# Second expert stage on sorted, padded tiles of 128 tokens, two experts per token

### Which function is being tuned?

```python
def _L0_ffn_ref(x, Wr, br, W1, b1, W2, b2):      # M, E, K = 512, 8, 2
    flat = x.reshape(-1, h)
    logits = flat @ Wr + br
    probs = jax.nn.softmax(logits, axis=-1)
    vals, idx = jax.lax.top_k(probs, K)
    w = vals / (jnp.sum(vals, axis=-1, keepdims=True) + EPS)
    for e in range(E):
        we = jnp.sum(w * (idx == e), axis=-1)
        hmid = jax.nn.gelu(flat @ W1[e] + b1[e], approximate=False)
        y = hmid @ W2[e] + b2[e]
        out_acc = out_acc + we[:, None] * y
        weight_acc = weight_acc + we
    out = out_acc / (weight_acc[:, None] + EPS)
...
x = x + 0.5 * _L0_ffn_ref(_layernorm(x), ...)
x = x + _L0_attn_ref(_layernorm(x), ...)          # 16 heads, key 16, value 64, softmax over the queries
x = x + 0.5 * _L0_ffn_ref(_layernorm(x), ...)
```

### What does the change do?

The first expert stage and attention stay. The second expert stage is replaced. Each half (1024 tokens, one batch entry) is routed by itself. A token's two picks get slots in eight lists, one per expert, each padded to a multiple of 128, so that 2 x 8 + 8 - 1 = 23 tiles of 128 slots always suffice, 46 in all. Ranks inside the lists come from products of the 0/1 selection with a triangular and an all-ones matrix. GpSimd writes each token's normalised row and its home index to its slots in DRAM by 16 indirect transfers per half. The rows come back in quads of four tiles. Per tile, TensorE transposes the input, makes the first layer as one plain fp32 product (tokens as the stationary side, 512 hidden columns moving, the raw weights addressed by the tile's expert number from a register), transposes the Gelu output in four pieces, and makes the second layer as four plain fp32 products. VectorE adds the biases, and GpSimd scatters the 128 result rows by their home index to a DRAM tensor. That tensor is read back, and VectorE adds both gated rows to the residual. Nothing of the weights is split in this stage. During attention the weights of all experts are loaded, the slots are blanked, and index patterns are made. The output projection is issued by the new stage.

```diff
 LN_EPS = 1e-5
 EPS = 1e-9
 SCALE = float(KD) ** -0.5
+HT = NT // 2
+TILES = 2 * HT + E - 1
+QT = 4
+QUADS = -(-TILES // QT)
+ROW = D + 1
+RSB = D + 4
+XRING, YRING = 3, 4
+SUMS = 7
+BLANK = 4 * N
 
 
 C_ID, C_PRI = 0, P
...
+        def rows_sync(sp):
+            with nc.allow_non_contiguous_dma(reason="bias rows, once"):
+                for mc in range(MC):
+                    sp.dma_start(b1d[:, mc, :], b1[:, :, mc]).then_inc(s_rows, 16)
+                sp.dma_start(b2d, b2.rearrange("d e -> e d")).then_inc(s_rows, 16)
+
+        def patterns_pool(pool):
+            nc.gpsimd.iota(home[:, :, :], [[N, 2], [P, HT]], base=0, channel_multiplier=1)
+            nc.gpsimd.iota(steps_i[:, :], [[1, QT * QUADS]], base=0, channel_multiplier=0)
+            nc.gpsimd.iota(full_i[:, :], [[P, HT]], base=0, channel_multiplier=0)
+            nc.gpsimd.memset(ones[:, :].bitcast(F32), 1.0)
+            nc.gpsimd.memset(blank[:, :], 0.0).then_inc(s_pat, 1)
+            pool.wait_ge(s_pat, 1)
+            nc.gpsimd.memset(blank[:, D:D + 1].bitcast(I32), BLANK)
+            nc.gpsimd.tensor_copy(steps[:, :], steps_i[:, :])
+            nc.gpsimd.tensor_copy(full[:, :], full_i[:, :])
+            nc.gpsimd.affine_select(below[:, :], ones[:, :], [[1, P]], ALU.is_gt, 0.0, base=0,
+                                    channel_multiplier=-1).then_inc(s_pat, 1)
+
+        def experts_sync(sp):
+            sp.wait_ge(s_pat, 2)
+            sp.dma_start(e1raw[:, :].rearrange("p (e n) -> p e n", e=E), w1.rearrange("e p n -> p e n")).then_inc(s_e1, 16)
+            sp.dma_start(e2[:, :].rearrange("p (e n) -> p e n", e=E), w2.rearrange("e p n -> p e n")).then_inc(s_e2, 16)
+            sp.wait_ge(s_rows, 16 * (MC + 1))
+            sp.dma_start(b2row[:, :], b2d.rearrange("e d -> (e d)").unsqueeze(0).broadcast_to([P, E * D])).then_inc(s_b2, 16)
+            for S in halves:
+                sp.dma_start(S.slots.rearrange("(j p) r -> p j r", p=P),
+                             blank[:, 0:ROW].unsqueeze(1).broadcast_to([P, TILES, ROW])).then_inc(s_blank[S.h], 16)
+
+        def sparse_sync(sp):
+            sp.wait_ge(s_s, HEADS)
+            sp.dma_start(b1bc[:, :], b1d.rearrange("e m p -> (e m p)").unsqueeze(0).broadcast_to([P, E * M])).then_inc(s_b1, 16)
+
+            def load_quad(Q):
+                h, q = divmod(Q, QUADS)
+                S = halves[h]
+                if q == 0:
+                    sp.wait_ge(S.sent, 16 * 2 * HT)
+                if Q >= XRING:
+                    wait_scattered(sp, quad_end(Q - XRING))
+                n = quad_size(Q)
+                sp.dma_start(xs_sb[:, Q % XRING, 0:n, 0:ROW],
+                             S.slots[q * QT * P:(q * QT + n) * P, :].rearrange("(j p) r -> p j r", p=P)
+                             ).then_inc(s_xs[Q % XRING], 16)
+
+            def load_picked(h):
+                S = halves[h]
+                sp.dma_start(yl[:, h, :, :, :], S.picked.rearrange("(k t p) d -> p k t d", k=2, p=P)).then_inc(S.yl, 16)
+
+            def store(g):
+                h, gg = divmod(g, 2)
+                sp.wait_ge(h_sum, 2 * HT * h + HT + (gg + 1) * TPG)
+                sp.dma_start(out_v[g], xt[:, g * TPG:(g + 1) * TPG, :]).then_inc(s_out, 16)
+
+            for Q in range(2 * QUADS):
+                load_quad(Q)
+                if Q == QUADS + XRING - 1:
+                    load_picked(0)
+            store(0)
+            store(1)
+            wait_scattered(sp, ALL)
+            load_picked(1)
+            store(2)
+            store(3)
+            sp.wait_ge(s_out, 16 * GR)
...
+        def sparse_pe(pe, outproj):
+            def group(h, g):
+                S = halves[h]
+                if g == 0:
+                    pe.wait_ge(s_o[0], NP * (h + 1))
+                    pe.wait_ge(s_o[1], NP * (h + 1))
+                for tt in range(TPG):
+                    last = outproj(h, g * TPG + tt, bank(2 * h + g)[:, tt * D:(tt + 1) * D])
+                last.then_inc(h_back, 1)
+
...
+            def rank(h):
+                S = halves[h]
+                pe.wait_ge(h_sel, h + 1)
+                nc.tensor.matmul(rank_cols(h), below[:, :], sel[:, h, :], start=True, stop=False)
+                for j in range(1, HT + 1):
+                    last = nc.tensor.matmul(rank_cols(h)[:, j * E:], ones[:, :], sel[:, h, 0:(HT + 1 - j) * E],
+                                            start=False, stop=(j == HT))
+                last.then_inc(h_rank, 1)
+
+            group(0, 0)
+            group(0, 1)
+            group(1, 0)
+            forward(0, 0)
+            forward(0, 1)
+            logits(0)
+            group(1, 1)
+            pe.wait_ge(s_pat, 2)
+            rank(0)
+            forward(1, 0)
+            forward(1, 1)
+            logits(1)
+            rank(1)
+
+            expert = {}
...
+
+            def turn(Q):
+                pe.wait_ge(s_xs[Q % XRING], 16 * (Q // XRING + 1))
+                if Q:
+                    pe.wait_ge(s_thi, Q)
+                else:
+                    pe.wait_ge(h_xf, 3)
+                for tt in range(quad_size(Q)):
+                    last = nc.tensor.transpose(bank(4)[:, tt * P:(tt + 1) * P], xs_sb[:, Q % XRING, tt, 0:D], ident)
+                last.then_inc(s_xt, 1)
...
+
+            def hidden(J):
+                h, Q, first, tt = tile_of(J)
+                if tt == 0:
+                    if Q % QUADS == 0:
+                        pe.wait_ge(h_te, h + 1)
+                    at = Q % QUADS * QT
+                    _, expert[Q] = nc.values_load_multi_w_load_instructions(
+                        ste[0:1, h, at:at + QT], engines=[mybir.EngineType.PE], min_val=0, max_val=E - 1)
+                    pe.wait_ge(s_thi, Q + 1)
+                if J == 0:
+                    pe.wait_ge(s_e1, 16)
+                    pe.wait_ge(h_res, 2)
+                if J >= 2:
+                    pe.wait_ge(s_pre, J - 1)
+                e = expert[Q][tt]
+                cols = slice(tt * P, (tt + 1) * P)
+                o = bank(J % 2)
+                nc.tensor.matmul(o, xT[:, Q % 2, cols], e1raw[:, bass.ds(e * M, M)], start=True, stop=True).then_inc(s_h, 1)
...
+            def middle(J):
+                pe.wait_ge(s_gel, J + 1)
+                if J >= 2:
+                    pe.wait_ge(s_hts, J - 1)
+                elif J == 0:
+                    pe.wait_ge(h_res, 4)
+                for mc in range(MC):
+                    last = nc.tensor.transpose(bank(2 + J % 2)[:, mc * P:(mc + 1) * P],
+                                               gel[:, J % 2, mc * P:(mc + 1) * P], ident)
+                last.then_inc(s_ht, 1)
...
+            def output(J):
+                h, Q, first, tt = tile_of(J)
+                pe.wait_ge(s_hts, J + 1)
+                if J >= 2:
+                    pe.wait_ge(s_ysb, J - 1)
+                else:
+                    pe.wait_ge(s_e2, 16)
+                    pe.wait_ge(h_xf, 4)
+                e = expert[Q][tt]
+                y = bank(5 + J % 2)[:, 0:D]
+                for mc in range(MC):
+                    last = nc.tensor.matmul(y, hts[:, J % 2, mc * P:(mc + 1) * P], e2[:, bass.ds(e * (MC * D) + mc * D, D)],
+                                            start=(mc == 0), stop=(mc == MC - 1))
+                last.then_inc(s_y, 1)
+
+            turn(0)
+            for J in range(ALL + 2):
+                if J < ALL:
+                    h, Q, first, tt = tile_of(J)
+                    hidden(J)
+                    if tt == 1 and Q + 1 < 2 * QUADS:
+                        turn(Q + 1)
+                if 1 <= J <= ALL:
+                    middle(J - 1)
+                if J >= 2:
+                    output(J - 2)
...
+            def gelu(J):
+                act.wait_ge(s_pre, J + 1)
+                if J >= 2:
+                    act.wait_ge(s_ht, J - 1)
+                nc.scalar.activation(gel[:, J % 2, :], pre[:, J % 2, :], ACT.Gelu).then_inc(s_gel, 1)
+
+            def turned(J):
+                act.wait_ge(s_ht, J + 1)
+                if J >= 2:
+                    act.wait_ge(s_y, J - 1)
+                nc.scalar.activation(hts[:, J % 2, :], bank(2 + J % 2), ACT.Copy).then_inc(s_hts, 1)
+
...
+            def biased(J):
+                h, Q, first, tt = tile_of(J)
+                if tt == 0:
+                    at = Q % QUADS * QT
+                    if Q % QUADS == 0:
+                        dve.wait_ge(h_te, h + 1)
+                    _, expert[Q] = nc.values_load_multi_w_load_instructions(
+                        ste[0:1, h, at:at + QT], engines=[mybir.EngineType.DVE], min_val=0, max_val=E - 1)
+                if J == 0:
+                    dve.wait_ge(s_b1, 16)
+                dve.wait_ge(s_h, J + 1)
+                if J >= 2:
+                    dve.wait_ge(s_gel, J - 1)
+                nc.vector.tensor_tensor(pre[:, J % 2, :], bank(J % 2), b1bc[:, bass.ds(expert[Q][tt] * M, M)],
+                                        ALU.add).then_inc(s_pre, 1)
...
```

(238 more changed lines are left out.)

294 lines of the change are left out of this document (213 added, 81 removed).

### What did one profiled run look like?

How to read it: one execution, slowest core, us unless ns; L and a number is a source line. 1 busy time by engine, 2 the same in 40 slices (tenths; PEclk the granted TensorE clock), 3 DMA queues, 4 the chain that set the end, 5 groups by cost and what they waited for, 6 DMA issues and landing times.

```text
span 779.0 us, 11809 instructions
## 1 busy us (share of the span) xinstructions
PE 770.6 (99%) x3645; PEld 464.0 (60%) x3645; DVE 675.6 (87%) x1350; ACT 615.9 (79%) x1018; POOL 200.4 (26%) x261
## 2 busy tenths in 40 slices
PE   8999999999999999999999999999999999999998
PEld 5778888888773333333333333333498788888887
DVE  7997878789769999999999999999547887878786
ACT  4886777676778999999999999999715767777763
POOL 3117522333301111111111112111112046333331
PEclk9999999999999999999999999999999999999999
DMA  7021212110473111111311111120000034102111
GB/s 207 28 112 54 109 54 108 55 54 1 162 284 114 42 49 54 55 55 55 110 55 54 55 55 55 54 82 1 2 1 1 28 112 150 66 22 86 55 54 55
DMA packets 25429, 54.65 MB, mean 70 GB/s; under 512 B 5280, under 2 KB 10784, under 8 KB 23328
## 3 DMA queue, kind: packets, MB, share of 16 engines
q1 hardware_dynamic: 25376, 54.00, 20.4%
HBM read 44.42 MB, written 9.57 MB: 69 GB/s over the span
## 4 chain that ended last, share of the span: by engine, by line
PE 91%; DVE 4%; ACT 2%; issue 1%; SPq 1%; DMA 1%; POOL 0%; DVEq 0%
PE ps L1008 30%; PE ps L996 11%; PE ps L440 7%; PE ps L441 7%; PE ps L429 7%; PE ps L442 7%; PE ps L431 7%; PE ps L430 7%; PE ps L1015 4%; DVE hlo L718 1%; ACT ef L1087 1%; PE ps L409 1%; DVE hhi L714 1%; PE ps L983 1%; PE ps L981 1%
## 5 line engine op out<-in xcount | busy, mean ns | idle before, releaser
L1151 DVE TENSOR_SCALAR_CACHE_REDUCE ef<-ps 128x1024 f32<-128x1024 f32 x256 | 307.2, 1214 | 6.6 <-PE ps L996 0.2
L1087 ACT ACTIVATE ef<-ef,nmax 128x1024 f32<-128x1024 f32 x256 | 293.9, 1148 | 8.9 <-DVE ef L1151 2.3
L1008 PE MATMUL ps<-ef,vs 128*64 128x512 f32 x1024 | 247.9, 605 | 0.2
L525 ACT ACTIVATE ps<-ps,b_sb 128x512 f32<-128x512 f32 x256 | 169.3, 664 | 88.0 <-PE ps L431 86.0
L718 DVE TENSOR_TENSOR hlo<-ps,hhi 128x512 fp32r<-128x512 f32 x256 | 165.5, 685 | 4.1
L1008 PEld LDWEIGHTS ps<-ef,vs 128*64 128x64 f32 x1024 | 62.6, 136 | 120.5 <-issue 108.2
L714 DVE CAST hhi<-ps 128x512 fp32r<-128x512 f32 x128 | 87.6, 685 | 46.9 <-ACT ps L525 46.8
L1195 POOL TENSOR_TENSOR vs<-V,rsum 128x128 f32<-128x128 f32 x128 | 51.3, 401 | 294.1 <-DVE rsum L1157 294.1
L574 POOL TENSOR_TENSOR acc<-acc,ysc 128x512 f32<-128x512 f32 x55 | 70.7, 1289 | 150.7 <-DVE ysc L741 150.1
L429 PE MATMUL ps<-xhi,w1lo 128*128 128x512 f32 x256 | 101.9, 398 | 0.8 <-DVE hlo L718 0.8
L440 PE MATMUL ps<-hhi,w2lo 128*128 128x512 f32 x256 | 100.9, 394 | 0.8 <-DVE gT L792 0.8
(11 more groups left out here) (106 smaller groups left out, 672.1 us busy)
## 6 DMA issues: line engine op xcount, KB each, us to landing
gb<-gates SPq DMA_DIRECT2D x16, 1024.0 KB, 4.6
qs<-qk_parts SPq DMA_DIRECT2D x32, 256.0 KB, 3.3
ks<-qk_parts SPq DMA_DIRECT2D x32, 256.0 KB, 4.0
w1raw<-in_w SPq DMA_DIRECT2D x16, 256.0 KB, 4.6
w2raw<-in_w SPq DMA_DIRECT2D x16, 256.0 KB, 5.2
qk_parts<-sthi SPq DMA_DIRECT2D x16, 256.0 KB, 2.3
qk_parts<-stlo SPq DMA_DIRECT2D x16, 256.0 KB, 3.0
xt<-in_x SPq DMA_DIRECT2D x4, 256.0 KB, 3.8
```

Source lines behind the costliest of these rows:

```text
L525: nc.scalar.activation(bank(mc), bank(mc), ACT.Gelu, bias=b1_sb[:, u, mc:mc + 1]).then_inc(F.gelu, 1)
L1008: last = nc.tensor.matmul(bank(6 + half)[x * VD:(x + 1) * VD, :], vs[:, t % VRING, x * VD:(x + 1) * VD], ef[:, (2 * t + x) % ERING, half * ...
L1087: nc.scalar.activation(ef[:, c, :], ef[:, c, :], ACT.Exp, scale=-1.0, bias=nmax[:, c:c + 1], accum_out=esum[:, c:c + 1]).then_inc(s_exp, 1)
L1151: nc.vector.tensor_scalar(ef[:, c, :], bank(slot_bank(u), 2), -1.0, None, ALU.mult, ALU.min, accum_out=nmax[:, c:c + 1]).then_inc(s_max, 1)
```

### How long did it take before?

| | |
|---|---|
| time, median of 3 | 781.24 us (780.89 to 781.43) |
| span of the profiled execution | 779.0 us |
| attention's last product starts, output projection starts | 559.59 us, 560.15 us |
| last store issued | 775.86 us |
| TensorE busy over the span | 770.6 us (99%) |
| TensorE busy, 640 to 760 us | 120.0 of 120 us |
| VectorE, ScalarE, GpSimd busy, 640 to 760 us | 99.8, 85.4, 50.4 us |
| granted TensorE clock | 1.00 in every stretch |

### Did it help?

The edit cost 3.1% of the run time.

The changed kernel takes 804.82 us (median of 4, 802.74 to 809.42) against 781.34 us for the kernel before, measured alongside (median of 4). The ratio is 1.0309, with a 95% interval of 1.0275 to 1.0343: slower by about 3%. Its profiled execution has a span of 804.9 us, against 779.0 us; it took 806.6 us in all, so differences between the two profiles overstate the 23.5 us between the medians by about 2 us.

A forecast was written before the change was run, and what follows sets the result against it. TensorE was taken to bound the replaced last stage. Tiles start near 625 us, plus 124 for tiles, 8 for the ring stall and 15 for the tail: 772 us of span, 774 us timed, between 748 and 808.

The forecast's parts named there:

- The step that failed: Before attention ends at 560.15 us: order of work unchanged, the change adding only loads and small patterns, with no time added.
- The sum for the new stage: From attention's end at 560.15 us to the end of the span, 772 us: head, tiles, ring stall and tail, 212 us.
- The head: Serial work before the first tile: projection 29 us, routing about 5, 16 indirect transfers 21, rank wait about 9; tiles near 625.
- The wait for the second half's ranks: Before the first tile, TensorE waits because the last rstd stands behind 16 indirect transfers in GpSimd's program: about 9 us more.
- An indirect transfer: On GpSimd, before the tiles: one GpSimd pass, 1.3 us each, so 21 us for 16.
- A tile: In the new expert stage: 2.4 us of TensorE plus 0.3 us for registers, 2.7 us each; 46 take 124 us.
- The stop around the second half's transfers: Among the tiles: the second 16 transfers hold up the first scatters, stalling the ring of four results by about 8 us.
- The tail: At the kernel's end: last scatter, reload of 1 MB (4.6 us), sums and store, about 15 us.
- The named way to the other side: Indirect transfers hold GpSimd 2 us, not 1.3: 11 us more before tiles, about as much at the ring; 796 us.

### Why the forecast of 774 us missed a measured 804.8 us

The forecast was 774 us, between 748 and 808, with 0.60 for faster. The kernel is slower by 3.1%. The time lies near the upper end of the range, but not for the reason that the range was made for.

**The step that failed: "Until attention ends at 560.15 us the order of work stays as it was, and the change adds only loads and small patterns there."** This puts the added transfers at nothing and gives no reason. The five that write the biases as rows carry only 20 KB, but as 5,120 single floats. They stand in SyncE's program ahead of the weights of the third expert. Issuing them took SyncE 36.5 us, where the four transfers before them took 0.43 us each. The pieces were not drained until near 80 us: the second part of the third expert's weights, issued at 57.65 us, took 21.9 us to land. TensorE stood still from about 54 to 83 us, and attention ended 32.5 us later than before.

**This is the main cause, and it is shown both ways.** The kernel before with nothing but these five transfers added takes 802.2 us instead of 780.9. The changed kernel with the same 20 KB in the same transfers at the same place, but in runs of 256 bytes, takes 774.6 us instead of 804.8. That is 30 us given back by 80 long pieces in place of 5,120 short ones. (In that kernel the biases arrive in the wrong order. Its transfers may also run over 16 DMA engines instead of 8; this was not tried apart, and twice the engines could at best halve a stall that is gone here.) The Trainium skill has a sentence for the count, in "DMA: Bandwidth & Descriptors", under "Why a DMA increments its semaphore by 16 and not by 1": "One descriptor moves one contiguous run of the last dim". The trace agrees: with the five transfers added, the kernel before has 5,160 packets more, all under 512 bytes, for 5,120 single floats.

**It is the draining, not only the issue.** With the transfers moved behind the first expert stage, SyncE was done issuing them by 198 us, before its first store of queries was due at 201 us, and still ScalarE waited 18.7 us for these stores; the kernel took 793.2 us, 18.6 us more than with the long runs. With three of the five transfers in the kernel before, the weights were issued by 33.9 us and ScalarE still waited 6.7 us for them, until 53 us; that kernel took 785.3 us against 780.9. The same page says, under "Queues, rings and completion order", that on each DMA engine the descriptors of a queue are consumed in ring order; both runs agree with that.

**The sum for the new stage was right, in part by luck.** It was 212 us from the end of attention, and the trace has 212.3 us (218.9 before). With the small pieces out of the way the whole kernel took 774.6 us, against 774 forecast, and 214.0 us of it from the end of attention. The tiles were put about 10 us too high and the rest about as much too low:

- The head, from the first projection product to the first tile, was put at 65 us. It took about 70 us (559.9 to 630.1 us in the kernel with long runs). The wait for the second half's ranks was put at about 9 us of this; from the end of the first 16 indirect transfers at 616 us to the first tile it took 14 us.
- An indirect transfer was estimated at 1.3 us of GpSimd. It holds GpSimd 0.97 us and the next starts 1.28 us after it: right.
- A tile was put at 2.7 us, of which 2.4 for TensorE. It took 2.19 us, and about 2.5 us with the work that comes once in four tiles: 114 us for 46 tiles, against 124 us.
- The stop around the second half's transfers was put at 8 us. TensorE was busy only 5.7 of 10 us there, and it waited once more, later, for four tiles of rows to come back from DRAM. From the first tile's first product to the last tile's took 121.6 us, about 10 us more than 45 steps of 2.48 us.
- The tail was put at 15 us. In the kernel with long runs it took 17 us, from TensorE's last work near 757 us: 2.1 us for the last scatter to land, 6.1 us for the reload of both rows of a token, 4 us of sums, then the store.

**The wait of TensorE for the second half's ranks before its first tile was seen rightly, and it comes from the order of GpSimd's program.** With one GpSimd operation, the last rstd, put ahead of the 16 indirect transfers instead of behind them, the kernel took 767.3 us instead of 774.6. The first tile came 3.5 us earlier, since TensorE then waited for the first rows from DRAM instead; about half of the gain came from the stop, where TensorE was now busy 9.4 of 10 us. In the kernel with long runs, during the wait for the ranks, the granted TensorE clock was 0.50, the 1.2 GHz level: the 16 router products of the second half took 3.23 us in the chain, and those of the first half, at the full clock, 2.06 us. The forecast had no term for this.

**The named way to the other side was the wrong one.** It was an indirect transfer of 2 us, and one took 1.28 us. The early transfers were in the diff and were given neither a price nor a chance.

What stays open: the five transfers cost 21.4 us in the kernel before but 30 us in the changed one, and a repeat confirmed the larger number (803.7 us against 781.2). In the repeat the queue came free about 7 us later than in the kernel before with the five transfers (78.4 against 71.7 us), and ScalarE waited 30.1 us instead of 23.9. What slows the draining there was not found.

### What carries over to other kernels?

Price a transfer by its number of contiguous pieces, not by its bytes or by how idle the DMA engines look, and look at what stands behind it in the same queue. A layout change by single elements should leave as few pieces as possible; having the host or an engine with slack make it is a way out that was not tried here. Moving it to a later place gave back only part (793.2 us against 804.8), because transfers behind it were due before it had drained. And where a serial head of small steps is built, order each engine's program so that the short operation that another engine waits for comes ahead of the long run of transfers.

### What did the runs show of the hardware?

- 5,120 four-byte pieces from DRAM to DRAM on SyncE's queue kept what stood behind them from landing until 60 to 70 us after they began: 9 to about 71 us in the kernel before with them, 9 to about 80 us in the changed kernel, 164 to about 225 us when issued late. With 3,072 pieces it was until about 53 us. That is 12 to 14 ns a piece; how many of the 16 DMA engines carried them, the profile does not say. In the changed kernel the engines' mean busy share was 0.63 and the rate 36 GB/s, from 9 to 80 us.
- The issue of a transfer, 0.43 us for most before the pieces, took longer among and behind them: the first four of the bias transfers took 0.9 to 12.5 us each, and an ordinary transfer of 256 KB behind them took 11.8 us to issue.
- Indirect transfers of 128 rows of 512 or 516 bytes hold GpSimd 0.97 us each, start 1.28 us apart, and land 2.3 us later (medians over 46 and 32 of them).
- Loading four expert numbers from SBUF took TensorE's queue 0.33 us a quad, and an address from a register added one operation of 46 ns to a first-layer product.
